# Layer 0's mixing stage on a ring of eight PSUM banks, with three batches in flight

**Trace summary.** One profiled execution on the slowest core, in us unless ns is written; L12 is line 12 of the kernel. 1 busy time (PEld: TensorE's weight loads), 2 busy tenths in 40 slices (PEclk: granted clock), 3 DMA queues, 4 the chain that ended last, 5 costly groups with the idle time before them and its releaser, 6 DMA issues. The chain is left out here.

```text
span 3659.7 us, 46312 instructions
## 1 busy us (share of the span) xinstructions
PE 3105.1 (85%) x14645; PEld 1866.1 (51%) x14645; DVE 2265.1 (62%) x6591; ACT 1341.7 (37%) x3038; POOL 1434.0 (39%) x995
## 2 busy tenths in 40 slices
PE   7848994877679997999999999699999568879996
PEld 4426663555445554444444445475666345445553
DVE  4579998888654442466666664522223488888884
ACT  4425552212246663334443443122332332333321
POOL 1436001454434443022222211133006688778881
PEclk9879997988889998999999998789999789989997
DMA  5566443222230000000000000312223100000000
GB/s 194 195 233 212 125 126 121 68 79 78 63 119 1 1 1 30 12 7 18 18 18 18 18 12 12 124 55 84 93 74 105 51 1 6 6 6 6 7 6 12
DMA packets 137946, 221.06 MB, mean 60 GB/s; under 512 B 12784, under 2 KB 106224, under 8 KB 136944
## 3 DMA queue, kind: packets, MB, share of 16 engines
q1 hardware_dynamic: 98896, 146.92, 12.1%
q0 software_dynamic: 18432, 50.36, 4.3%
q10 hardware_dynamic: 20384, 20.84, 1.7%
HBM read 107.45 MB, written 110.62 MB: 60 GB/s over the span
## 5 line engine op out<-in xcount | busy, mean ns | idle before, releaser
L2214 DVE CUSTOM_DVE_ANT_0 a_ps_s<-a_ps_s,a_hide_row,a_fmax 128x384 f32<-128x384 f32 (+3 forms) x512 | 249.4, 555 | 170.2 <-PE a_ps_s L1921 170.0
L3421 POOL TENSOR_TENSOR c_prod<-c_q,c_k 128x2048 f32<-128x2048 f32 x64 | 294.2, 4624 | 30.8 <-DVE c_y L3472 30.8
L2126 POOL TENSOR_SCALAR_AFFINE_SELECT a_probs<-a_probs 128x512 f32<-128x512 f32 x128 | 79.7, 635 | 565.6 <-ACT a_probs L2403 565.6
L3421 POOL TENSOR_TENSOR c_prod<-c_att,c_v 128x2048 f32<-128x2048 f32 x64 | 288.1, 4538 | 0.0
L1422 POOL TENSOR_TENSOR a_probs<-a_probs,a_causal 128x512 f32<-128x512 f32 (+1 forms) x96 | 157.4, 1651 | 215.5 <-ACT a_probs L1651 215.5
L3312 PE MATMUL c_side<-c_w_e,c_h2T 128*128 128x512 f32 x512 | 236.7, 621 | 0.0
L1651 ACT ACTIVATE a_probs<-a_ps_s 128x512 f32<-128x512 f32 (+1 forms) x384 | 170.8, 539 | 119.7 <-PE a_ps_s L1291 119.7
L2403 ACT ACTIVATE a_probs<-a_ps_s 128x512 f32<-128x512 f32 (+1 forms) x384 | 171.9, 539 | 91.1 <-PE a_ps_s L1943 90.6
L703 PE MATMUL p_side<-p_w_expert,p_sortedT 128*128 x636 | 175.4, 399 | 0.0
L3312 PEld LDWEIGHTS c_side<-c_w_e,c_h2T 128*128 128x128 f32 x512 | 102.5, 202 | 125.5 <-issue 125.2
L2782 POOL DMA_INDIRECT b_rows<-y_scratch,b_slot_int x64 | 62.9, 982 | 240.3 <-issue 240.3
(11 more groups left out here) (477 smaller groups left out, 7384.2 us busy)
## 6 DMA issues: line engine op xcount, KB each, us to landing
p_sorted_in<-sorted_scratch SPq DMA_DIRECT2D x39, 512.0 KB, 5.0
y_scratch<-p_y_out SPq DMA_DIRECT2D x39, 512.0 KB, 3.2
sorted_scratch<-all_zero ACTq DMA_DIRECT2D x1, 12160.0 KB, 57.7
sorted_scratch<-all_zero SPq DMA_DIRECT2D x1, 9088.0 KB, 30.4
b_sorted_in<-sorted_scratch SPq DMA_DIRECT2D x17, 512.0 KB, 4.5
y_scratch<-b_y_out SPq DMA_DIRECT2D x17, 512.0 KB, 3.2
sorted_scratch<-all_zero ACTq DMA_DIRECT2D x1, 8192.0 KB, 31.9
all_x_res<-x SPq DMA_DIRECT2D x8, 512.0 KB, 4.7
```

The lines of the kernel that those rows point to most:

```text
L2214: last = nc.vector.tensor_tensor_reduce(out=there, in0=there, in1=hide_row[:, (TT - 1 - t) * P:], scale=HD ** -0.5, scalar=fmax[i % 2][:, ...
L3421: nc.gpsimd.tensor_tensor(out, left[:, heads].broadcast_to([P, HALF, HEADS, HD]), right.broadcast_to([P, HALF, HEADS, HD]), ALU.mult).then ...
```

**Starting point.**

| What | Value |
|---|---|
| Median of 3 runs | 3633.17 us (3632.19 to 3657.33) |
| Profiled execution, its own time | 3661.42 us |
| Span of that execution | 3659.7 us |
| TensorE busy over the span | 3105.1 us (85%) |
| VectorE busy over the span | 2265.1 us (62%) |
| ScalarE busy over the span | 1341.7 us (37%) |
| GpSimd busy over the span | 1434.0 us (39%) |

**Computes.**

```python
q      = state of the recurrence for each token        # computed in the stage before
inv    = q_next / (q + 1)                              # factors of the running sum
total  = scan(v, inv)                                  # total = (total + v) * inv
y      = (v * exp(time_first) + total) / (q + exp(time_first)) * r
x1     = xn + y                                        # rows
hn     = (x1 - mean(x1)) / sqrt(var(x1) + 1e-5)
h      = hn * ln2_g + ln2_b                            # applied on columns, as hT
kk     = relu(h_shifted @ Wck) ** 2                    # 256 -> 1024
rr     = sigmoid(h_shifted @ Wcr)                      # 256 -> 256
out    = x_res + x1 + (kk @ Wcv) * rr                  # 1024 -> 256
out   += sum over 4 of gate[n] * expert_row[slot[n]]   # combine
```

**Patch.** All of it is in `layer0_mix`. The PSUM tiles `ps_t`, `ps_kk`, `ps_rr` and `ps_kv` are replaced by one ring of eight banks. TensorE's order becomes `turn_y(0)`, `turn_hn(0)`, `turn_y(1)`, and then for each batch i: up-projection, gate, `turn_hn(i + 1)`, down-projection, `turn_y(i + 2)`. A batch takes sixteen banks, two rounds of the ring, so each piece falls on the same bank in every batch: the up-projection's blocks 4 and 5 take the banks of the down-projection of the batch before, and blocks 6 and 7 those of the next batch's turned y.

VectorE no longer normalises and no longer writes `hT`. Its order per i becomes `new_rows(i + 1)` (the L1006 addition, in two halves), `finish(i - 1)` (the product in two halves, written over `rr`), `measure(i + 1)` (moments and the addition to `x_res`), `values(i + 2)`, `combine(i - 1)`. ScalarE takes the normalising (`rows_normalised`, between the two halves of the squares) and `hT` (`columns`). GpSimd makes the shift that ScalarE needs with two more 128x4 operations, and its order per i becomes `read_q(i + 2)`, `shifts(i + 1)`, `gather(i)`. SyncE's load of xn becomes a step of its own.

```diff
-        mixed = room.sb("mixed", TT, D)
-        ps_t = room.ps("ps_t", 2 * T)
-        ps_kk = [room.ps(f"ps_kk{n}", T) for n in range(2)]
-        ps_rr = room.ps("ps_rr", TT, D)
-        ps_kv = room.ps("ps_kv", TT, D)
+        side = Ring(room, "side", 8)
...
+            def turn_y(i):
+                pe.wait_ge(y_ready, ONE + i + 1)
+                for half in range(2):
+                    ps = side.take("y", i, half)
+                    pe.wait_ge(*side.bank_free("y", i, half))
+                    for n in range(2):
+                        t = 2 * half + n
+                        for k in range(KD):
+                            last = nc.tensor.transpose(ps[:, n * D + k * P:n * D + (k + 1) * P],
+                                                       y[:, k, t * P:(t + 1) * P], ident[:])
+                    last.then_inc(side.filled("y", i, half), 1)
...
+            def up(i):
+                for k in range(KD):
+                    pe.wait_ge(*side.when_freed("hn", i, k))
+                for n in range(NF):
+                    ps = side.take("kk", i, n)
+                    pe.wait_ge(*side.bank_free("kk", i, n))
...
+            def down(i):
+                pe.wait_ge(kk_ready, ONE + NF * (i + 1))
+                for half in range(2):
+                    ps = side.take("kv", i, half)
+                    pe.wait_ge(*side.bank_free("kv", i, half))
...
+            turn_y(0)
+            turn_hn(0)
+            turn_y(1)
+            pe.wait_ge(weights_in, ONE + 3 * DMA)
+            for i in range(B):
+                up(i)
+                receptance(i)
+                if i + 1 < B:
+                    turn_hn(i + 1)
+                down(i)
+                if i + 2 < B:
+                    turn_y(i + 2)
...
-                sp.wait_ge(x1_ready, ONE + i)
+
+            def load_rows(i):
+                sp.wait_ge(x1_ready, ONE + 2 * i)
                 sp.dma_start(xn[:], io.xn_scratch[i]).then_inc(xn_in, DMA)
...
             load_batch(0)
+            load_rows(0)
...
-            for i in range(1, B):
-                load_batch(i)
+            load_batch(1)
+            for i in range(B):
+                if i + 1 < B:
+                    load_rows(i + 1)
+                if i + 2 < B:
+                    load_batch(i + 2)
...
+            def shifts(i):
+                if i:
+                    pool.wait_ge(hn_ready, ONE + i)
+                ln.pool_rstd(pool, i)
+                pool.wait_ge(ln.rstd_done, ONE + i + 1)
+                nc.gpsimd.tensor_tensor(neg_mean[:, 0, :], ln.moments[:, :, 0], ln.rstd[:], ALU.mult).then_inc(shift_step, 1)
+                pool.wait_ge(shift_step, ONE + i + 1)
+                nc.gpsimd.tensor_tensor(neg_mean[:, 1, :], keep.zero[:, 0:TT], neg_mean[:, 0, :],
+                                        ALU.subtract).then_inc(shift_ready, 1)
...
             read_q(0)
-            ln.pool_rstd(pool, 0)
             read_q(1)
+            shifts(0)
             for i in range(B):
-                if i + 1 < B:
-                    ln.pool_rstd(pool, i + 1)
                 if i + 2 < B:
                     read_q(i + 2)
+                if i + 1 < B:
+                    shifts(i + 1)
                 gather(i)
...
+            def new_rows(i):
                 dve.wait_ge(xn_in, ONE + DMA * (i + 1))
-                dve.wait_ge(x1_added, ONE + i)
-                nc.vector.tensor_tensor(x1[:].rearrange("p a d -> p (a d)"), ps_t[:],
-                                        xn[:].rearrange("p a d -> p (a d)"), ALU.add).then_inc(x1_ready, 1)
-                dve.wait_ge(x1_ready, ONE + i + 1)
...
+            def measure(i):
+                if i:
+                    dve.wait_ge(shift_ready, ONE + i)
                 ln.vector_moments(dve, lambda t: x1[:, t, :], i)
-                dve.wait_ge(hn_turned, ONE + i)
-                ln.vector_apply(dve, lambda t: x1[:, t, :], lambda t: hn[:, t, :], i).then_inc(hn_ready, 1)
                 xb = x_res[:, TT * i:TT * (i + 1), :]
                 nc.vector.tensor_tensor(xb, xb, x1[:], ALU.add).then_inc(x1_added, 1)
-                dve.wait_ge(hn_turned, ONE + i + 1)
-                dve.wait_ge(rr_done, ONE + i)
-                for k in range(KD):
-                    last = nc.vector.tensor_scalar(hT[:, k, 1:T + 1], ps_t[:, k * T:(k + 1) * T], cols[:, k, 0:1],
-                                                   cols[:, k, 1:2], ALU.mult, ALU.add)
-                last.then_inc(hT_ready, 1)
 
             def finish(i):
-                dve.wait_ge(rr_ready, ONE + i + 1)
-                dve.wait_ge(kv_done, ONE + i + 1)
+                for half in range(2):
+                    dve.wait_ge(rr_ready, ONE + 2 * i + half + 1)
+                    dve.wait_ge(*side.when_filled("kv", i, half))
+                    nc.vector.tensor_tensor(halves(rr, half), side.bank("kv", i, half), halves(rr, half),
+                                            ALU.mult).then_inc(side.freed("kv", i, half), 1)
...
             values(0)
-            rest(0)
-            for i in range(B - 1):
-                values(i + 1)
-                rest(i + 1)
-                finish(i)
+            new_rows(0)
+            measure(0)
+            values(1)
+            for i in range(B):
+                if i + 1 < B:
+                    new_rows(i + 1)
+                if i:
+                    finish(i - 1)
+                if i + 1 < B:
+                    measure(i + 1)
+                if i + 2 < B:
+                    values(i + 2)
                 if i:
                     combine(i - 1)
             finish(B - 1)
-            combine(B - 2)
             combine(B - 1)
...
+            def rows_normalised(i):
+                act.wait_ge(shift_ready, ONE + i + 1)
+                if i:
+                    for k in range(KD):
+                        act.wait_ge(*side.when_filled("hn", i - 1, k))
+                for t in range(TT):
+                    last = nc.scalar.activation(hn[:, t, :], x1[:, t, :], ACT.Identity, bias=neg_mean[:, 1, t:t + 1],
+                                                scale=ln.rstd[:, t:t + 1])
+                last.then_inc(hn_ready, 1)
...
+            def columns(i):
+                if i:
+                    for half in range(2):
+                        act.wait_ge(*side.when_filled("rr", i - 1, half))
+                for k in range(KD):
+                    act.wait_ge(*side.when_filled("hn", i, k))
+                    nc.scalar.activation(hT[:, k, 1:T + 1], side.bank("hn", i, k), ACT.Identity, bias=cols[:, k, 1:2],
+                                         scale=cols[:, k, 0:1]).then_inc(side.freed("hn", i, k), 1)
...
+            def gate_rows(i):
+                if i:
+                    act.wait_ge(batch_done, ONE + i)
...
+            rows_normalised(0)
+            columns(0)
             for i in range(B):
+                squares(i, 0, NF // 2)
+                if i + 1 < B:
+                    rows_normalised(i + 1)
+                squares(i, NF // 2, NF)
+                gate_rows(i)
+                if i + 1 < B:
+                    columns(i + 1)
```

156 lines of the change are left out of this document (77 added, 79 removed).

**Forecast.** The prediction took VectorE's loop, 47.0 us a batch, to bound the stage. Start, periods of 39.0 (four) and 35.0 (one), and one final `combine` end it at 956.0 instead of 1004.8: 3633.2 - 48.8 = 3584.4 us, range 3563 to 3611.

**Effect.**

| | before | after |
|---|---|---|
| median of the runs, us | 3633.17 (3632.14 to 3657.33, 5) | 3593.77 (3584.94 to 3623.59, 5) |
| profiled execution, us | 3661.42 | 3623.59 |
| its span, us | 3659.7 | 3621.9 |
| stage: first reciprocal to the end of the last combine, us | 608.73 to 1004.82 = 396.1 | 609.38 to 959.10 = 349.7 |

Behind each range stands the number of runs.

What follows compares the result with a forecast made beforehand.

Steps and rivals of the forecast that it cites:

- The sum of a batch: VectorE's operations in one batch of the changed stage: claimed to add up to 35.0 us, from 47.0 before.
- The waits are gone: VectorE's three waits per batch, for y, GpSimd's deviation and the down-projection: claimed removed, 5.56 us.
- T: Start of `new_rows(i + 1)` on VectorE, the zero point from which the prediction timed each batch; T' is the next batch's.
- The start: Stage's start: `turn_y(1)` ahead of `up(0)` moves the first up-projection from 645.54 to 659.6, costing 14 us.
- What is late next: Middle batches: `read_q(i + 3)` comes late and meets `combine` in four batches, periods 39.0 four times and 35.0 once.
- The gathers: GpSimd's sixteen gathers per batch: 21.2 us before, 2 us added beside `values`, so `read_q` starts about T + 32.4.
- The price: Loss per meeting of `read_q` with `combine`: between 3.7 (one addition after each operation) and 5.3 (all held), taken as 4.0.
- Middle and end: Five periods of 191.0 us bring i = 6 to 886.2; `down(6)`, batch 7 and one `combine` end the stage at 956.0.
- No meeting: Rival: `read_q` falls on `new_rows` and `finish`, so `combine` isn't held; all periods 35.0, 3568 us; chance 0.18.
- GpSimd's queue: Rival: gathers at 2.0 + 0.3 us throughout make GpSimd the bound; period 44.1, 3614 us; chance 0.11.
- TensorE stays at 1.2 GHz: Rival: TensorE's clock stays low after idling, its 33 us becoming 66 a batch; about 3765 us; chance 0.04.
- A new wait: Rival: the string through TensorE, ScalarE and GpSimd closes at 47 us as before; 3628 us; chance 0.04.

Runs made afterwards that it cites:

- e1: Changed kernel with second buffers for `inv` and `den`, `read_q(i + 3)` directly behind the shifts: stage 327.4 us, median 3580.07 us, ratio to before 0.9809.
- e2: Changed kernel with one added wait, GpSimd starting `read_q(i + 2)` only after `combine(i - 2)`: stage 331.5 us, median 3579.36 us, ratio to before 0.98.
- e8: Changed kernel with normalising put back on VectorE (L121), without ScalarE's normalising and GpSimd's shifts: stage 359.9 us, median 3620.8 us, ratio to before 0.9914.
- e7: Changed kernel executed again, unaltered: stage 349.6 us, layer 3 746.8 us, median 3601.66 us, ratio to before 0.9866.
- e4: Kernel before with second buffers for `inv` and `den`, `read_q(i + 2)` behind all sixteen gathers: stage 439.7 us, median 3691.76 us, ratio 1.01.
- e5: Kernel before with second buffers for `inv` and `den`, `read_q(i + 2)` between gathers 13 and 14: stage 422.3 us, median 3685.62 us, ratio 1.0101.
- e3: Changed kernel with TensorE's `up(0)` ahead of `turn_y(1)` and ScalarE's batch 0 squares first: stage 344.9 us, median 3612.78 us, ratio to before 0.988.
- e6: Changed kernel with second `inv` and `den` buffers, `up(0)` ahead of `turn_y(1)`, `combine(7)` ahead of `finish(7)`: stage 314.4 us, median 3583.20 us, ratio to before 0.9804.

**Why the prediction was right.**

**The sum of a batch.** 35.0 us forecast, 34.8 to 34.9 measured where nothing meets (the last period of after, most of e1). Its terms came from rows of before and each held within 0.3 us, but for a gap of 0.46 in the third period. The split halves are 1.28 and 1.29, as the earlier trace rows said.

**The waits are gone.** Right, as the view of waits shows. The string through TensorE, ScalarE and GpSimd that I had put at T + 38.9 at most wasn't the bound: e1 brings it to 34.9.

**The start.** The first up-projection was forecast at 659.6 and started at 659.60; `new_rows(2)` was forecast at 695.2 and started at 694.22. The first up took 15.9 where I had 16.6. The stage itself began 0.65 us later than before, so counted from there the start was 1.6 us shorter than forecast.

**What is late next.** Named rightly: `read_q` meets `combine` in four batches, in each of them. Two sizes in it were off.
- The gathers. I added 2 us to their 21.2 for being held, and they took 21.3 (703.13 to 724.42), so `read_q` began at T + 30.2 and not at T + 32.4. Single gathers were longer (1.87 us at 716.16), but few. The Trainium skill's inference (SBUF — State Buffer, Who interferes with whom), by which descriptor generation isn't held up by such VectorE operations, gave T + 30.3. It fits the start better than my term did, and still doesn't account for the single ones. The 2.2 us by which I had `read_q` late changed nothing in the sum, since it meets the additions either way.
- The price. I took 4.0 between 3.7 (one addition after each) and 5.3 (all held). It was 5.3. This is the term that was mis-sized: 1.3 a batch. With the rest of the batch 0.2 to 0.3 shorter, and the one gap of 0.46, the five periods took 195.5 us (694.22 to 889.73) for 191.0, 4.5 more. I had chosen by the row that looked nearest, L121 before, where each of four operations took 1.32 to 1.38 us. The case that the earlier trace rows shows has only one GpSimd operation and can't tell the two apart.

**The rule on the shared port.** That two SBUF inputs on VectorE and a reading GpSimd instruction exclude each other was borne out: additions held, reciprocals and PSUM operations not, in e1 and e2. The Trainium skill (SBUF — State Buffer, SBUF: two separate sides) says that whichever of the two starts first has the shared ports for its whole instruction and the other "fully blocks". The 1.5 us of each held addition in e8 agree with that. The 5.8 us don't: that addition waited for four, though its record starts ahead of `read_q`'s. And two SBUF inputs aren't the only case: L121 of before reads one tensor, `x`, and two small columns of factors, and took 5.21 us instead of 1.50 beside `read_q`.

**Middle and end.** T of i = 6 was forecast at 886.2 and came at 889.73, which is the 4.5 above less the 1.0 of the start. `down(6)` was to end at T + 30.0 and ended at T + 29.4; batch 7 took TensorE the 31.2 us told; the stage ended at 959.1 for 956.0.

**The whole.** Against the stage the saving is 46.4 of 48.8. The number came out nearer than its terms: the periods took 4.5 us more than forecast, the start 1.6 less and the end 0.4 less, and that these offset each other was luck. Against the medians it is 39.4, and 3584.4 was forecast where 3593.77 came; in the second comparison (e7) the ratio 0.9866 is 49 us of 3659. Neither contradicts 46.4. The 8.6 us that the first profiled execution is short of its stage's gain lay in layer 3 and were gone in the second.

**The rivals.** *No meeting* and *GpSimd's queue*: `values` never waited for `read_q`, and four `combine` were held. *TensorE stays at 1.2 GHz*: it doesn't stay there, but it falls there. The granted clock was 1.00 in the first two periods and 0.95, 0.93 and 0.90 in the next three, after the longer bank waits. Such a wait costs 1.5 us in the half after it (8.64 against 7.13), under VectorE's work. *A new wait*: none.

**What to carry to other kernels.**

- When GpSimd work that reads SBUF has to run beside VectorE, put it beside operations that weren't held here: a reciprocal (e1), a sum or product of one PSUM and one SBUF tensor (e2). One SBUF input alone is no guarantee, as L121 of before shows. To be free to place it, it needs a second buffer and one more batch of lead; the buffer alone can lose (43.6 us of the stage in e4, 26.2 in e5).
- Price such a meeting at up to the whole unbroken train of GpSimd operations (after, e3, e5), not at one of them. One operation may slip in after each instead (before, e2, e8), and it isn't known what decides. Look for it in the profile as an operation whose longest duration is ten times its median.
- Judge a change of some 1% by the stage that it touches. Executed again, the stage was the same within 0.2 us in the changed kernel, 1.1 in e1's, 1.5 in e6's and 4.0 in the kernel before, where the whole time of the changed kernel spread over 39 (3584.94 to 3623.59). So a difference of 4 us between two stages can be chance as well.

**What the hardware showed that I had not expected.**

- One addition of 0.48 us stood 5.8 us through four back-to-back GpSimd operations (after, e3, e5), while elsewhere a VectorE operation got in at the boundary between two (L121 in before, e2, e8). In the three kernels where `combine` was held through all four, `read_q` started directly behind a gather; in the others it started after a wait or behind short operations. That is three against three and no run isolates it. In layer 3 both happen without a gather near.
- The gathers themselves were hardly touched: sixteen in 21.3 us beside a reciprocal, scans and two-input products, with one at 1.87 us and one at 1.37.
- L121 of before, a scaling of one SBUF tensor, was held by the same GpSimd operations that left the reciprocal (also one SBUF tensor) at its 6.5 us in e1.
- The group of sixteen two-input operations in layer 3 took between 31.8 and 80.9 us from one execution to the next, and the whole layer moved with it.
